# Reordering table loads, a weight scaling and the third gate tile in the tail of a Perceiver layer

## The diff under test

In ACT's list the first load of the sigmoid's table set goes from ahead of `save_sums` to just ahead of `gate_tile(0)`, the load of the Ln and Exp set from behind to ahead of the rows `mixed3`, and `gate_tile(2)` from behind to ahead of `normalise(2, ...)`. In PE's list the first half of `gate_tile(2)` goes ahead of `project_out(3)`. In DVE's list `scale_weight(2)` goes from behind `refine_for_act(2)` to ahead of `add_batch(3)`. No instruction is added or removed.

```diff
@@ ACT @@
             normalise(1, x_hat2, D - 1)
-            act.preload_act_table_set(SIGMOID)
             save_sums(BATCH)
             tail_rows_to_sbuf("sums3", None)
             tail_rows_to_sbuf("xhat0", (attn_in_psum, 2))
             tail_rows_to_sbuf("xhat1", (attn_in_psum, 3))
             half_step(0, slice(0, T * D))
             spread_weight(0)
+            act.preload_act_table_set(SIGMOID)
             gate_tile(0)
             spread_weight(1)
             half_step(1, slice(0, T * D))
             gate_tile(1)
+            act.preload_act_table_set(NAT_LOG_EXP)
             tail_rows_to_sbuf("mixed3", None)
-            act.preload_act_table_set(NAT_LOG_EXP)
             spread_weight(2)
             rstd_guess(2)
             act.preload_act_table_set(SIGMOID)
+            gate_tile(2)
             normalise(2, x_hat2, D - 1)
-            gate_tile(2)
             tail_rows_to_sbuf("xhat2", (qkvg_in_psum, 2))
             gate_tile(3)
             tail_rows_to_sbuf("xhat3", (qkvg_in_psum, 4))
@@ PE @@
             gate_tile(1)
             mixed_quad(3)
             running(0)
+            gate_half(2, 0)
             project_out(3)
-            gate_tile(2)
+            gate_half(2, 1)
             running(1)
             gate_half(3, 0)
             xhat2_quad(2)
@@ DVE @@
             gate_tile(1)
             weight_codes(1)
             run(0)
+            scale_weight(2)
             add_batch(3)
             mean_variance(2)
             refine_for_act(2)
-            scale_weight(2)
             gate_tile(2)
             run(1)
             gate_tile(3)
```

## The program it belongs to

```python
x = x + xattn(layernorm(x), ctx, Wq, Wk, Wv, Wp, focusing_factor)   # x: (4, 256, 256), ctx: (4, 4096, 256)

def attn(x, W_qkv, b_qkv, W_gate, b_gate):
    q, k, v = split(x @ W_qkv.T + b_qkv, 3)
    kv_state = cumsum(k * v, axis=1)
    g = sigmoid(x @ W_gate.T + b_gate)
    return q * kv_state * g
x = x + attn(layernorm(x), ...)

def fake_quant_nvfp4(x, global_scale):          # blocks of 16
    sc8 = fp8(clip(amax(abs(xb)) / 6 * global_scale, 0, 448))
    dq = sc8 / global_scale
    return fp4(clip(abs(xb) / dq, 0, 6)) * sign(xb) * dq
hidden = silu(q4(x) @ q4(gate_w).T) * (q4(x) @ q4(up_w).T)
x = x + q4(hidden) @ q4(down_w).T               # q4 is fake_quant_nvfp4, applied to layernorm(x)
```

## Where the time went without the edit

| quantity | value |
|---|---|
| median of 3 runs | 476.4 us (476.32 to 477.56) |
| the profiled execution | 476.32 us, span 474.6 us |
| DVE busy | 447.5 us (94%) |
| PE busy | 384.5 us (81%) |
| ACT busy | 361.0 us (76%) |
| chain that ended last | DVE 79%, PE 10%, ACT 6%, issue 3%, DMA 1% |

### Its profile

One profiled execution on the slowest core, in us unless ns is written; L12 is line 12 of the kernel. 1 busy time (PEld: TensorE's weight loads), 2 busy tenths in 40 slices (PEclk: granted clock), 3 DMA queues, 4 the chain that ended last, 5 costly groups with the idle time before them and its releaser, 6 DMA issues.

```text
span 474.6 us, 5931 instructions
## 1 busy us (share of the span) xinstructions
PE 384.5 (81%) x1877; PEld 304.1 (64%) x1880; DVE 447.5 (94%) x684; ACT 361.0 (76%) x950; POOL 7.3 (2%) x22
## 2 busy tenths in 40 slices
PE   1997659998898998997997997991999899628664
PEld 1876547786786876886886885891976455214333
DVE  6799999999999999999999999999998889899994
ACT  2569985997997987997978978885438668666764
POOL 2001000000000000000000000000000000000000
PEclk9998778999999999999999999997899999867978
DMA  7990000230230230140140041032020000000001
GB/s 234 355 298 0 1 0 1 78 100 1 81 98 1 63 115 1 45 134 0 42 130 8 18 130 32 1 94 85 0 90 0 0 3 0 1 0 0 23 23 44
DMA packets 27070, 27.65 MB, mean 58 GB/s; under 512 B 1184, under 2 KB 26784, under 8 KB 27040
## 3 DMA queue, kind: packets, MB, share of 16 engines
q1 hardware_dynamic: 26736, 27.27, 17.9%
q0 software_dynamic: 160, 0.01, 0.0%
q10 hardware_dynamic: 144, 0.00, 0.0%
HBM read 26.22 MB, written 1.05 MB: 57 GB/s over the span
## 4 chain that ended last, share of the span: by engine, by line
DVE 79%; PE 10%; ACT 6%; issue 3%; DMA 1%; SPq 0%; ACTq 0%; DVEq 0%
DVE focus_words L1289 8%; DVE mask L1369 8%; DVE focus_words L1269 8%; DVE sorted L1325 4%; DVE level L1295 4%; DVE level L1296 4%; DVE sorted L1326 4%; DVE merge L1338 4%; PE bank L815 3%; DVE sorted L1198 3%; DVE sorted L1331 2%; DVE sorted L1330 2%; DVE keymax L1328 2%; DVE merge L1336 2%; DVE amax L1167 2%
## 5 line engine op out<-in xcount | busy, mean ns | idle before, releaser
L815 PE MATMUL bank<-WkT,rows_T 128*128 128x256 f32 x512 | 128.6, 399 | 30.5 <-ACT rows_T L433 30.5
L815 PEld LDWEIGHTS bank<-WkT,rows_T 128*128 128x128 f32 x512 | 97.8, 199 | 48.4 <-ACT rows_T L433 35.9
L910 PE MATMUL bank<-ctx_words,focus_words 128*128 128x257 f32 x512 | 115.0, 382 | 3.5 <-ACT focus_words L532 3.5
L910 PEld LDWEIGHTS bank<-ctx_words,focus_words 128*128 128x128 f32 x512 | 99.3, 197 | 16.0 <-ACT focus_words L532 5.5
L520 ACT ACTIVATE focus_words<-focus_words,shift,ff 128x256 f32<-128x256 f32 x136 | 79.8, 590 | 0.6
L486 ACT ACTIVATE focus_words<-bank 128x256 f32<-128x256 f32 x136 | 50.1, 381 | 28.0 <-PE bank L815 28.0
L532 ACT ACTIVATE focus_words<-focus_words,row_scale 128x256 f32<-128x256 f32 x136 | 56.2, 514 | 11.5 <-DVE row_scale L1282 11.5
L433 ACT ACTIVATE rows_T<-bank 128x512 f32<-128x512 f32 x78 | 44.2, 595 | 18.2 <-PE bank L788 18.2
L788 PE MATMUL bank<-ident,ctx_words 128*128 128x128 f32 x256 | 38.4, 279 | 3.5 <-DMA ctx_words<-in_ctx_dram 2.8
L1369 DVE TENSOR_TENSOR mask<-focus_words,fifth 128x2048 bf16<-128x2048 f32 x17 | 39.0, 2292 | 0.5
L788 PEld LDWEIGHTS bank<-ident,ctx_words 128*128 128x128 f32 x256 | 31.6, 144 | 11.5 <-DMA ctx_words<-in_ctx_dram 5.2
(11 more groups left out here) (198 smaller groups left out, 577.3 us busy)
## 6 DMA issues: line engine op xcount, KB each, us to landing
ctx_words<-in_ctx_dram SPq DMA_DIRECT2D x32, 512.0 KB, 3.9
ctx_words<-in_L_ffn_gate_w_dram SPq DMA_DIRECT2D x2, 1024.0 KB, 8.0
ctx_words<-in_L_ffn_up_w_dram SPq DMA_DIRECT2D x2, 1024.0 KB, 9.0
xs<-in_x_dram SPq DMA_DIRECT2D x4, 256.0 KB, 5.0
ctx_words<-in_L_ffn_down_w_dram SPq DMA_DIRECT2D x2, 512.0 KB, 10.0
ctx_words<-in_L_ffn_down_w_dram SPq DMA_DIRECT2D x1, 1024.0 KB, 4.6
out_dram<-xs SPq DMA_DIRECT2D x3, 256.0 KB, 2.1
gateT<-in_L_attn_W_qkv_dram SPq DMA_DIRECT2D x1, 512.0 KB, 6.4
```

What stands on the lines that cost most here:

```text
L815: ins = pe.matmul(proj_bank[m][:, t * D:(t + 1) * D], rows_T[:, m % 2, 2 * t + k, :], WT[:, k, :], start=(k == 0), stop=(k == KT - 1))
L910: ins = pe.matmul(sum_bank[k][:, 0:GW], heads_half(expo[slot][:, t, :], k), ctx_ring[:, s, t, :], start=(s == 0 and t == 0), stop=(s == PE ...
```

## Expected

The prediction took DVE to bound the kernel and summed 2.3 us (scaling), 0.1 us (moved sigmoid load) and 0.5 us (gate tile ahead of normalisation) to a 2.9 us delay, with little given back: 479.2 us, range 478.0 to 480.3 us.

## On the chip

Slower: a run takes 0.66% more time than it did.

| | before | after |
|---|---|---|
| median of 4 runs | 476.59 us (476.32 to 477.56) | 479.76 us (479.39 to 480.03) |
| ratio | | 1.0066, 95% interval 1.0046 to 1.0087 |
| the profiled execution | 476.32 us, span 474.6 us | 480.76 us, span 479.0 us |
| DVE busy | 447.5 us | 447.5 us |
| DVE's waits from the last batch's addition to the half step of the third weight | 0.30 + 0.96 + 0.30 = 1.6 us | 0.31 + 1.22 + 2.08 + 0.59 = 4.2 us |

The loss is 3.2 us by the medians and 2.2 to 4.1 us by the interval of the ratio. DVE does the same work in the same 447.5 us; it waits longer. The record lists 14 executions of the changed kernel in all, from 477.89 to 480.94 us with a median of 480.03 us.

A forecast was written before the change was run, and what follows sets the result against it.

The forecast's parts named there:

- DVE's wait of 0.96 us for the third gate tile: Idle time of DVE in the tail; the prediction called filling it no gain, since the path to the gates comes later.
- about as long: Forecast for DVE's wait for the third gate tile after the change, compared with 0.96 us before.
- some 2 us: Forecast of how much more DVE would wait for the fourth gate tile.
- DVE's product for the third tile: DVE's next product, at 382.09 before; forecast only 0.3 us later, the normalisation of 2.07 us no longer ahead of it.
- 0.5 us more on the path to the transposes: ACT reading out the third gate tile ahead of the normalisation, delaying the transpose at 380.59 by some 0.5 us.
- the 1.88 us of gate matmuls behind the transposes: PE's gates, taken as finishing the third tile; claimed to come 2.9 us later with the transpose ahead of them.
- lie beside the guess: Claim that the weight scaling, 2.28 us, used to lie beside ACT's guess, table load and normalisation.
- 2.21 to 2.3 us apart: Starts of the scaling's neighbours on DVE, from which the addition and the guess were put 2.3 us later.
- its sum: Delay of transpose, gates, fourth gate tile and DVE's half step: 2.3 + 0.1 + 0.5 = 2.9 us.
- 0.1 us, from the first sigmoid load: Estimated cost of the moved first sigmoid load on ACT, now between a spreading and a gate tile.
- The earlier load of the Ln and Exp set, and the half gate tile: Moved Ln and Exp load and PE's moved half, both claimed to hide behind the later addition.
- little is given back: Claim that behind 386 us DVE is nearly without idle time, so little of the delay is recovered.

## Review

### Why the prediction was right

**What the kernel lost.** The change made the kernel slower by 3.2 us in the medians (476.59 to 479.76 us). The main cause is the scaling of the third weight, 2.2 us of DVE time, which was moved ahead of the addition of the last attention batch. It used to start at 378.84 us, behind ACT's guess of the normalisation, and ran while ACT loaded the sigmoid's table set and normalised. Ahead of the addition it delays the guess, the load and the normalisation, since ACT waits for DVE's statistics: for 2.37 us before the change and 4.95 us after it. With this move alone in the kernel before, DVE got the half step, ACT's conversion of the weight that DVE rounds on, 2.20 us later, and its wait for the third gate tile rose from 0.96 to 3.16 us; with this move alone taken out of the changed kernel the half step came 2.21 us earlier, and the kernel took 477.56 us, against 476.8 us of the kernel before in the same series of runs. These delays are counted from one instruction of DVE, `gate_tile(0)`, that starts 0.22 us earlier in the trace of the changed kernel (368.45 instead of 368.67 us).

**The wait that was to be filled.** The prediction said that DVE's wait of 0.96 us for the third gate tile would not be filled, as the scaling is put ahead of the very work that ends this wait. It measured 1.22 us after the change, where "about as long" was forecast, and the fourth tile has a new wait of 2.08 us, where some 2 us were forecast. DVE's product for the third tile came 0.34 us later, where 0.3 us was forecast.

**The order on ScalarE.** ACT's read of the third gate tile ahead of the normalisation was put at 0.5 us more on the path to the transposes. Made alone it delayed the half step by 0.55 us. DVE took the third tile itself 1.0 us earlier (the wait was gone), but the path did not go through it.

**What the prediction read inexactly.** It took the 1.88 us of gate matmuls behind the transposes for the end of the third tile's gates; by PE's list they are the second half of the fourth gate tile, and the third was done ahead of the transposes. It let the scaling lie beside the guess as well, but the guess had ended 0.7 us before the scaling began. And it put the scaling at 2.3 us from neighbours "2.21 to 2.3 us apart", where it moved the half step by 2.20 us. The first two change no term of its sum.

**The moved loads and TensorE's order.** They were put at 0.1 us, from the first sigmoid load that now stands between a spreading of scales and a gate tile. Made together, without the scaling and the gate order, they delayed the half step by 0.10 us. The earlier load of the Ln and Exp set, and the half gate tile ahead of the last projection, were not tried one by one; in the trace of the changed kernel they lie ahead of waits for DVE of 4.95 us on ACT and 1.84 us on PE. The load takes 1.28 us wherever it stands. The Trainium skill, "ScalarE: Activation LUTs", section "What ACT_TABLE_LOAD costs", gives about 1283 ns for it, and this trace agrees; the same section adds a drain of about 1380 ns for a switch, and no such time is seen here, as the guess's last activation starts at 380.01, takes 0.21 us, the load starts at 380.23 and the next activation at 381.52.

**Nothing given back.** The prediction said that DVE is nearly without idle time behind this part, so that little is given back. In plain differences, without the 0.22 us, DVE is 2.61 us late from 387 us until 455 us, and 2.48 us late at its last product, so 0.13 us is given back. It does wait there, for 0.31, 0.86, 0.30 and 0.19 us, but these waits are as long after the change as before. The ends of the waits moved along with DVE, so its idle time absorbed nothing.

**What the sum left open.** The path gives 2.84 us, and the sum of the prediction was 2.9 us from 0.1, 0.5 and 2.3, which measured 0.10, 0.55 and 2.20 us. The forecast of 479.2 us was 0.56 us below the measured 479.76 us: it stood 2.8 us above the 476.4 us known for the kernel before, which measured 476.59 us beside the changed one, and the loss was 3.2 us. The path's delay lies inside the interval of the ratio (2.2 to 4.1 us), so these runs do not show whether the further 0.3 us is real. But the four kernels that hold a part of the change err to the same side: against the 476.8 us of the kernel before in 27 runs, the changed kernel with the scaling put back was 0.76 us slower, and the kernel before was 3.0 us slower with the scaling alone moved, 0.83 us with the gate order alone and 0.45 us with the loads and TensorE's order, while their half steps came 0.63, 2.20, 0.55 and 0.10 us late. Each of these delays lies inside the interval of its ratio, and as the four share one base, an error of it would push all the same way; the cause of the excess stays open. A cause that the traces do show for a scatter of that size is the granted clock of TensorE in the last stage, told at the end; that it makes up the rest on average was not shown.

### What to carry to other kernels

Before filling an engine's wait with other work, look at what ends the wait: if that is a chain that the same engine starts, work laid ahead of the start delays the chain by all of its own time, here 2.20 of 2.2 us, and fills nothing. The place for such work is between the start of the chain and its end, where the kernel before had it. And of two consumers behind one table load, look at which result goes through more engines before the bottleneck needs it, and try that one first: here 0.5 us of gate tile ahead of the normalisation removed one wait of 0.96 us and made another of 1.19 us, and the half step came 0.55 us later.

### What the runs showed of the hardware

The end of the kernel, whose code is the same in all six kernels, differs by up to 2 us between their profiled executions, and not by how late DVE comes to it. From the start of DVE's last product to the end of the span it took 474.6 - 466.93 = 7.67 us in the kernel before and 476.3 - 466.63 = 9.67 us in the kernel with the loads and TensorE's order alone, whose DVE was even 0.30 us earlier there. With the scaling alone moved it was 9.57 us, with the gate order alone 8.30 us, and with the scaling put back 8.98 us. DVE's last product in the kernel before, in the one with the loads and TensorE's order alone, and in the changed one:

```profile
466.93 0.69 DVE L1215 TENSOR_TENSOR ctx_words<-low,ctx_words 128x1024 bf16<-128x1024 bf16 x1
```

```profile
466.63 0.69 DVE L1216 TENSOR_TENSOR ctx_words<-low,ctx_words 128x1024 bf16<-128x1024 bf16 x1
```

```profile
469.41 0.69 DVE L1216 TENSOR_TENSOR ctx_words<-low,ctx_words 128x1024 bf16<-128x1024 bf16 x1
```

The stage table of the first two (us, busy time and count by engine, then the granted clock of TensorE, DMA share, GB/s), the kernel before first:

```profile
468.00:472.00 4.00, 3.94 (x27) 2.95 (x25) 0.00 (x0) 1.70 (x4) 0.00 (x0) 0.79 0.00 0
```

```profile
468.00:472.00 4.00, 4.00 (x18) 2.77 (x17) 0.00 (x0) 1.50 (x2) 0.00 (x0) 0.50 0.00 0
```

At 0.50 of the clock, the 1.2 GHz level, PE was busy for the whole 4.00 us with 18 matmuls of this stage; at a mean of 0.79 it took 27 of them in 3.94 us (the two stretches don't hold quite the same matmuls). The last group of eight matmuls of the down projection, 128x256 bf16, shows it by itself, in the timeline of PE of the kernel before and then of the changed kernel:

```profile
470.90 1.04 PE L1054 MATMUL bank<-downT,focus_words 128*128 128x256 bf16 x8
```

```profile
474.51 1.85 PE L1054 MATMUL bank<-downT,focus_words 128*128 128x256 bf16 x8
```

From DVE's last product on, the changed kernel's profile took 479.0 - 469.41 = 9.59 us. That is 1.92 us more than in the kernel before, which with DVE's plain delay of 2.48 us makes the 4.4 us between the two spans. The kernel with the loads and TensorE's order alone has the same slow end in its profile, yet over 10 runs its time was at most 1.0 us above the kernel before (interval of the ratio 0.9989 to 1.0021). So an end slower by 2 us is not its usual one. How often the changed kernel ends slowly was not measured, as one trace of each was kept, and a part of its loss can lie there. PE had waited 2.72 us for DVE ahead of the last transposes in the kernel before, 1.98 us in the changed one and 4.39 us with the scaling alone moved, and the last two ended slowly; so the length of that wait alone does not tell which kernel ends at the higher clock. The granted clock was 1.00 over the 1.04 us of the last eight matmuls before and 0.55 over their 1.85 us in the changed kernel. The Trainium skill, "TensorE: Matmul & The Clock Gate", section "What's actually happening", says that the array's clock is either 1.2 or 2.4 GHz; the 1.04 and 1.85 us of the same eight matmuls agree with two levels about a factor of two apart.
